# Order of work on each engine in an attention and mixture-of-experts layer: shared pieces first in TensorE's slots, K's second convolution later, the row table in two halves

## The chip, the cores and the metric

The kernel runs on one core of one Trainium2 chip. The metric is device time in microseconds (us) of one execution. TensorE (PE) does the matmuls, VectorE (DVE), ScalarE (ACT) and GpSimd (POOL) the rest, SyncE (SP) issues most DMAs. Each engine runs its own instructions in order and waits on semaphores for the others.

## The reference

One layer of a transformer on two sequences of 2048 tokens with 256 features: attention by a delta rule over chunks of 64 tokens, then two shared experts and the best two of eight routed ones.

```python
q, k, v = silu(causal_conv4(xn @ Wq)), ...          # xn = layernorm(x); q, k scaled to norm 1 per head
A  = einsum('nihd,njhd->nij', k * beta, k)          # per chunk of 64
T  = inverse of (I + strictly lower part of A)
W, U = T @ (k * beta), T @ (v * beta)
u_i = U - W * diag(S);  o = q * diag(S) + rowsum(q * k) * u_i;  S = S + k^T u_i     # over the chunks
x  = x + (o * rsqrt(mean(o * o) + eps) * g) @ Wo
xm = layernorm(x)
shared = sum over 2 experts of gelu(xm @ Wfc^T) @ Wproj^T
top2   = the best two experts by sigmoid(xm @ centroids^T + bias), weights by softmax
return x + xm + shared + sum over top2 of weight * expert(xm)
```

## The kernel before

**Attention.** The 4096 tokens are eight groups of 512. `run_attention` (L281) is called once by each engine with that engine's own functions. It counts steps t from 0 to 11, and in each step 16 slots; in a slot it calls, in this order, `back` for group t-2 (the inverse of the 64x64 blocks, by five updates X <- X + Z, each from a product Y, a transpose XT and a product Z), `tail` for group t-3 (the recurrence over chunks, the norm, the output projection and the router's logits), `front` for group t-1 (projections, convolutions, head sums, transposes of K, the matrix A), `ahead` for group t (the layer norm of the input `xn` and its transposes `xnT`), and then pieces of the shared experts: `down` for group t-5 and `up` for group t-4, for the first seven groups. A step is therefore one walk of every engine through work of four groups; "fed" steps are those with shared pieces (4 to 11). The up pieces lie in slots 8 to 15, the down pieces in slots 1, 3, 5 and 6.

**Names.** On TensorE: L1195 a projection, L1185 the sums over heads (`ssq` of K, `oss` of the output), L1176 the copies of K turned to token order (`tokK0`, `tokK1`), L1169 the transposes of `xn` and others, L1257 Y, L1259 XT, L1264 Z, L1274 and L1283 the recurrence, L1300 the output projection (slot 8, which marks a step in the trace), L1338 and L1349 up (plain and paired), L1358 down, L1394 and L1395 the ranks of the router, L1409 the row table, L1420 the turn of a late tile. On VectorE: L1512 a convolution (three passes), L1561 the update X + Z, L1639 the end of the recurrence's scan, L1693 and L1066 (ScalarE) the low and high half of the hidden layer, L1707 the addition of a shared tile, L1764 the router's mask, L1769 to L1794 the router's positions, L1809 to L1817 the one-hot columns and lanes of the table, L1863 the low half of a late tile (`x_low`), L1848 the low half of a weight piece. GpSimd's L816 squares the output, L862 multiplies the columns of the table. ScalarE's L1052 makes `xn`, L1061 is gelu.

**Late stage.** `late_units` (L242) then orders units: ten of the five early tiles by two shared experts, 36 routed tiles of 256 rows (the first four are paired: their halves may have two experts), a loop over the later ones, and four final shared tiles. For a unit k it calls up of k+1, the turn of the tile after, down of k, and then `spare` and `between`. Routed weights come in 40 pieces of 512 KB through two staging buffers (`wstage`), 16 of them during steps 9 and 10, the others by `LOADS` after each unit. The router's work: the mask (part 0) and the positions (part 1) stand behind step 11's slots, the one-hot rows behind units 0 to 3, and the table's 64 matmuls behind unit 3; from its result GpSimd gathers the routed tiles. The order is written out by hand everywhere; a `Ring` of PSUM banks hands out a bank in the order of the list of fills.

## Time and profile before

| | us |
|---|---|
| median of the runs (3 runs) | 1338.53 (1337.09 to 1343.42) |
| profiled execution | 1338.55 |
| span of its profile | 1336.7 |
| TensorE busy | 1148.4 (86%) |
| VectorE busy | 690.7 (52%) |
| ScalarE busy | 620.2 (46%) |
| GpSimd busy | 370.0 (28%) |

The mean granted clock of TensorE is 0.932 of full speed. The chain of work that ended last is TensorE for 68%, VectorE for 12% and ScalarE for 7% of the span. The attention ends at about 648 us, the first routed tile starts at 778 and the loop ends near 1205. The stretches between two output projections of TensorE, from step 4 to step 8, are 71.0, 69.0, 71.1 and 69.0 us. A timeline row gives the start, the time until the group's last end, engine, line, operation, tiles, shape and count, and in brackets the idle time of the engine just before with what released it.

### The profile page before, as it was taken

To read this page: it belongs to the slowest core of one execution; us is meant where nothing else is said; L and a number is where in the kernel's file an instruction comes from. 1 tells how busy PE (TensorE), PEld (TensorE's weight loads), DVE (VectorE), ACT (ScalarE), POOL (GpSimd) and SP (SyncE) were. 2 spreads that over 40 slices of the span, in tenths; PEclk is the share of its full clock that TensorE was granted. 3 is DMA by queue.
4 is the path that set the end of the run, shared out by engine and by line. 5 is a ranking of instruction groups with operands and counts; after the bars stand their busy time and mean duration, and the time that the engine had idled before them with its cause. 6 is when DMAs were issued, how large, how long until landed. Compare 5 with 4: busy or idle time off the path is not lost.

```text
span 1336.7 us, 25637 instructions
## 1 busy us (share of the span) xinstructions
PE 1148.4 (86%) x9320; PEld 974.2 (73%) x9321; DVE 690.7 (52%) x1193; ACT 620.2 (46%) x1117; POOL 370.0 (28%) x294
## 2 busy tenths in 40 slices
PE   2686868898989899858699989999999999996786
PEld 1465657686868788756589777999999999994664
DVE  2577657575757565674587532333333333333444
ACT  2564445556565656354344553444444444442221
POOL 0225252524252435122012011121111111106542
PEclk9787879899989999988899999999999999997878
DMA  3012020202020102244222511111111111124443
GB/s 120 22 58 63 1 72 1 72 9 72 9 72 9 56 3 93 72 134 119 80 80 64 158 41 37 45 51 50 49 49 47 47 47 54 48 71 144 134 130 103
DMA packets 59528, 86.37 MB, mean 65 GB/s; under 512 B 7232, under 2 KB 49088, under 8 KB 59328
## 3 DMA queue, kind: packets, MB, share of 16 engines
q1 hardware_dynamic: 52160, 65.42, 15.7%
q0 software_dynamic: 7296, 19.93, 5.5%
q8 instruction: 52, 0.85, 0.3%
q14 instruction: 20, 0.16, 0.0%
HBM read 60.16 MB, written 25.17 MB: 64 GB/s over the span
## 4 chain that ended last, share of the span: by engine, by line
PE 68%; DVE 12%; ACT 7%; issue 6%; POOL 3%; DMA 2%; SPq 1%; ACTq 0%; DVEq 0%; POOLq 0%
PE ps L1358 24%; PE ps L1338 22%; PE ps L1195 5%; PE ps L1349 3%; PE ps L1185 2%; PE ps L1257 2%; PE ps L1300 2%; PE ps L1264 2%; DVE W L1512 2%; POOL W L796 2%; PE ps L1169 2%; PE ps L1420 1%; DMA wstage<-in_w_ffn 1%; ACT ps L1061 1%; DVE late_room L1693 1%
## 5 line engine op out<-in xcount | busy, mean ns | idle before, releaser
L1358 PE MATMUL ps<-W,late_room 128*128 (+1 forms) x3264 | 383.7, 276 | 23.3 <-issue 22.3
L1338 PE MATMUL ps<-late_room,W 128*128 128x256 f16 x3072 | 372.0, 282 | 27.0 <-DVE late_room L1863 12.6
L1358 PEld LDWEIGHTS ps<-W,late_room 128*128 128x128 f16 x3264 | 321.9, 99 | 74.7 <-issue 32.2
L1338 PEld LDWEIGHTS ps<-late_room,W 128*128 (+1 forms) x3072 | 309.1, 101 | 77.5 <-issue 13.5
L1061 ACT ACTIVATE ps<-ps 128x512 f32<-128x512 f32 x272 | 158.2, 583 | 420.6 <-PE ps L1338 349.2
L1693 DVE SCALAR_TENSOR_TENSOR late_room<-ps,late_room 128x512 f16<-128x512 f32 x272 | 181.9, 688 | 283.1 <-ACT late_room L1066 270.8
L1066 ACT ACTIVATE late_room<-ps 128x512 f16<-128x512 f32 x272 | 155.9, 596 | 2.5
L1512 DVE SCALAR_TENSOR_TENSOR W<-W 128x512 f32<-128x512 f32 x144 | 113.1, 786 | 15.9 <-ACT W L934 12.5
L1195 PE MATMUL ps<-W 128*128 128x512 f16 x384 | 98.0, 399 | 1.5 <-DVE W L1687 1.5
L915 ACT COPY W<-ps 128x512 f32<-128x512 f32 x112 | 61.1, 589 | 70.9 <-PE ps L1257 40.1
L1169 PE MATMUL ps<-idt,W 128*128 128x128 f32 x256 | 39.6, 302 | 59.6 <-ACT W L1052 31.3
L1169 PEld LDWEIGHTS ps<-idt,W 128*128 128x128 f32 x256 | 30.9, 153 | 64.9 <-issue 20.4
L897 POOL DMA_INDIRECT W<-ys_d,pos_i x64 | 62.1, 970 | 57.1 <-DVE W L1887 18.0
L1912 DVE TENSOR_SCALAR late_room<-ps 128x512 f32<-128x512 f32 x36 | 24.9, 692 | 101.4 <-PE ps L1358 101.4
L1195 PEld LDWEIGHTS ps<-W 128*128 128x128 f16 x384 | 39.3, 106 | 40.7 <-issue 10.1
L1257 PE MATMUL ps<-W 128*128 128x128 f32 x320 | 48.4, 299 | 22.5 <-DVE W L1561 20.5
L1257 PEld LDWEIGHTS ps<-W 128*128 128x128 f32 x320 | 43.8, 210 | 26.8 <-DVE W L1561 23.0
L796 POOL TENSOR_TENSOR W<-W 128x512 f32<-128x512 f32 x40 | 53.1, 1359 | 30.6 <-ACT W L993 30.6
L853 POOL COPY gath<-idx 128x2 int32 x26 | 4.7, 182 | 201.7 <-PE ps L1420 201.7
L840 POOL DMA_INDIRECT late_room<-x2n_d,idx x20 | 19.6, 978 | 141.7 <-PE ps L1420 138.7
L1707 DVE SCALAR_TENSOR_TENSOR late_room<-ps,late_room 128x512 f32<-128x512 f32 x32 | 22.0, 686 | 70.0 <-PE ps L1358 51.5
L840 POOL DMA_INDIRECT late_room<-x2n_d,gath x52 | 49.9, 961 | 28.4 <-POOL gath L853 20.4
(178 smaller groups left out, 1371.7 us busy)
## 6 DMA issues: line engine op xcount, KB each, us to landing
wstage<-in_w_ffn SPq DMA_DIRECT2D x40, 512.0 KB, 3.8
ys_d<-late_room SPq DMA_DIRECT2D x36, 256.0 KB
late_room<-in_x SPq DMA_DIRECT2D x8, 512.0 KB, 4.9
W<-in_x SPq DMA_DIRECT2D x8, 512.0 KB, 4.6
x2n_d<-W SPq DMA_DIRECT2D x8, 512.0 KB, 3.1
base_d<-W SPq DMA_DIRECT2D x8, 512.0 KB, 4.6
late_room<-base_d SPq DMA_DIRECT2D x16, 256.0 KB
acc_d<-late_room SPq DMA_DIRECT2D x12, 256.0 KB
```

Of the source, the lines that this page charges most:

```text
L796: pool.tensor_tensor(CT[:, s - 1], AT, masks[:, s].unsqueeze(1).to_broadcast([P, GT, P]), ALU.mult).then_inc(masked, 1)
L840: pool.indirect_dma_start(out=xg[t.par][:, c], out_offset=None, in_=x2n_d, in_offset=bass.IndirectOffsetOnAxis(ap=rows, axis=0)).then_inc( ...
L897: pool.indirect_dma_start(out=yrow[k % YROWS][:, c], out_offset=None, in_=ys_d, in_offset=bass.IndirectOffsetOnAxis(ap=pos_i[:, c, t:t + 1 ...
L1061: act.activation(up_bank(n, c), up_bank(n, c), ACT.Gelu, scale=1.0 / (X_SCALE * W_SCALE)).then_inc(gelu_done, 1)
L1066: act.activation(hs[b][:, 0, 2 * c:2 * c + 2].rearrange("p f t -> p (f t)"), up_bank(n, c), ACT.Copy, scale=H_SCALE).then_inc(h_high, 1)
L1169: by_tile(ring, n, name, lambda to, k: pe.transpose(to, src[:, k, d * P:(d + 1) * P], idt[:]))
L1195: last = pe.matmul(to, wp[:, hw, d, m * P:(m + 1) * P], xnT[:, hx, d], start=(q == 0), stop=(q == len(parts) - 1))
L1257: by_tile(bk, n, f"Y{s}", lambda to, k: pe.matmul(to, CT[:, s - 1, k], X[b][:, k], start=True, stop=True))
L1338: last = pe.matmul(up_bank(n, c)[:, f * XT:(f + 1) * XT], weight(slot, d, hw, cols), x_halves[:, hx, d], start=(q == 0), stop=(q == len(pa ...
L1358: last = pe.matmul(down_bank(b)[:, c * D:(c + 1) * D], hs[b][:, hh, f, c * P:(c + 1) * P], weight(slot, DB + f // 4, hw, cols), start=(q = ...
L1512: dve.scalar_tensor_tensor(conv_at(m, b), pre[:, m, t:t + GRP], cw[:, m, t:t + 1], conv_at(m, b), ALU.mult, ALU.add).then_inc(conv_step, 1)
L1693: dve.scalar_tensor_tensor(lo, up_bank(n, c), H_SCALE, hi, ALU.mult, ALU.subtract).then_inc(h_low, 1)
```

## The change

1. On TensorE alone, `lead=True`: the shared pieces of a slot come first in it, ahead of `back`, `tail`, `front` and `ahead`.
2. K's second convolution (and its silu) one slot later, so behind the inverse's update of slot 3; projection 5 ahead of the head sums; `tokK0` one slot earlier than `tokK1`, and `tokK1` ahead of projection 1.
3. `xn` on ScalarE from slot 9 to 8; the second transpose of `xn` from slot 10 to 11.
4. SyncE loads the first two early tiles and the nine constants of the router in the last group's turn, behind the last product of that group's inverse, no longer behind the last stores; scratch memory is laid out anew for that.
5. The router's ranks and positions come behind the first late tile's up (`spare(0)`); the table is made in two halves (behind units 2 and 4), each with its own columns, lanes and multiplication, the first half's scratch used again for the second; `LOADS` spreads the weight pieces more evenly.
6. The expert registers of a paired tile are loaded once for up and down.

```diff
-ROUTER_AT = [(0, GROUPS + 3), (7, GROUPS + 3)]
-ROUTER_STEPS = {0: (2,), 1: (3,), 2: (4, 5), 3: (6,)}
+ROUTER_AT = (0, GROUPS + 3)
+ROUTER_STEPS = {0: (2,), 1: (3,), 2: (5,), 3: (4,), 4: (6,)}
-LOADS = [1, 1, 1, 0, 0, 3, 3, 3, 3, 1]
+LOADS = [1, 1, 1, 2, 1, 2, 2, 2, 2, 2]
...
-            for stage, n, last in ((back, t - 2, GROUPS), (tail, t - 3, GROUPS), (front, t - 1, GROUPS), (ahead, t, GROUPS),
-                                   (down, t - 5, FED), (up, t - 4, FED)):
+            own = ((back, t - 2, GROUPS), (tail, t - 3, GROUPS), (front, t - 1, GROUPS), (ahead, t, GROUPS))
+            fed = ((down, t - 5, FED), (up, t - 4, FED))
+            for stage, n, last in (fed + own if lead else own + fed):
...
+                if n == GROUPS - 1:
+                    sp.wait_ge(xn_ready, GT * GROUPS)
+                    load_tile(early_tile(0))
+                    load_tile(early_tile(1))
+                    sp.wait_ge(*bk.full(GROUPS - 1, f"Z{LEVELS - 1}"))
+                    for dst, src in ((scr["rc"], block_tri), (scr["prefc"], pref), (scr["biasc"], bias),
...
-                    silu(3)
...
                 if slot == 4:
+                    silu(3)
+                    project(5)
                     act.wait_ge(*fr.full(n, "ssq"))
                     act.copy(ssq, fr.bank("ssq")[:, 0:GT * NH]).then_inc(fr.empty(n, "ssq")[0], 1)
-                    project(5)
...
-                if slot == 9:
+                if slot == 8:
                     act.wait_ge(nmr_ready, n + 1)
...
                 if slot == 4:
+                    project(5)
                     pe.wait_ge(squares, DB * (n + 1))
                     head_sums(fill(fr, n, "ssq"), sqK).then_inc(fr.sem_full, 1)
-                    project(5)
                 if slot == 5:
                     project(0)
+                    turn_out(fr, n, "tokK0", Kr, 0)
                 if slot == 6:
+                    turn_out(fr, n, "tokK1", Kr, 1)
                     project(1)
-                    for h in range(2):
-                        turn_out(fr, n, f"tokK{h}", Kr, h)
...
-            run_attention(front, back, tail, ahead, down=down_piece, up=up_piece, extra=rank_at)
+            run_attention(front, back, tail, ahead, down=down_piece, up=up_piece, lead=True)
...
-                slots = [slot_of(t, c) for c in range(XB)] if paired(t) else [slot_of(t, e)] * XB
+                slots = pair_slots[t.i] if paired(t) else [slot_of(t, e)] * XB
...
+            def spare(k):
+                if k == 0:
+                    rank_rows()
...
-                if slot in (1, 2):
-                    convolve(CONV_ORDER[slot - 1])
+                if slot in (1, 3):
+                    convolve(CONV_ORDER[slot // 2])
...
             def split(k):
+                if k == 0:
+                    router(1)
```

VectorE in step 3, slots 2 to 4, before: the end of the recurrence's scan (L1617 to L1639), the second convolution (L1512), the update of slot 3 (L1561), the statistics of the input (L1482).

```order
L1617 TENSOR_TENSOR W<-W 128x1024
L1620 TENSOR_TENSOR W<-W 128x16
L1622 TENSOR_TENSOR W<-W 128x16
L1635 TENSOR_TENSOR W<-W,ps 128x16
L1639 SCALAR_TENSOR_TENSOR W<-W 128x16
L1512 SCALAR_TENSOR_TENSOR W<-W 128x512 x3
L1561 TENSOR_TENSOR W<-W,ps 128x512
L1482 BN_STATS W<-late_room 128x6 x4
```

After (L1629 to L1651 the scan, L1573 the update, L1523 the convolution, L1493 the statistics):

```order
L1629 TENSOR_TENSOR W<-W 128x1024
L1632 TENSOR_TENSOR W<-W 128x16
L1634 TENSOR_TENSOR W<-W 128x16
L1647 TENSOR_TENSOR W<-W,ps 128x16
L1651 SCALAR_TENSOR_TENSOR W<-W 128x16
L1573 TENSOR_TENSOR W<-W,ps 128x512
L1523 SCALAR_TENSOR_TENSOR W<-W 128x512 x3
L1493 BN_STATS W<-late_room 128x6 x4
```

The second convolution has gone from ahead of the update of slot 3 to behind it.

TensorE in step 5, slots 8 to 12, before: the output projection (L1300), up pieces (L1338), Z (L1264), A (L1229), edges (L1238), the transposes of `xn` (L1169, eight in a row), the start of the inverse (L1244).

```order
L1300 MATMUL ps<-W 128x256 x8
L1338 MATMUL ps<-late_room,W 128x256 x12
L1264 MATMUL ps<-W 128x128 x4
L1229 MATMUL ps<-W 128x128 x8
L1338 MATMUL ps<-late_room,W 128x256 x12
L1238 MATMUL ps<-W 128x8 x2
L1169 MATMUL ps<-idt,W 128x128 x8
L1338 MATMUL ps<-late_room,W 128x256 x12
L1244 MATMUL ps<-idt,W 128x128 x4
L1338 MATMUL ps<-late_room,W 128x256 x12
```

After, from the first up piece of slot 8 on (L1345; L1264 is now Y, L1271 Z, L1307 the output projection, L1236 A, L1245 edges, L1176 transposes):

```order
L1345 MATMUL ps<-late_room,W 128x256 x12
L1264 MATMUL ps<-W 128x128 x4
L1266 MATMUL ps<-idt,W 128x128 x4
L1307 MATMUL ps<-W 128x256 x8
L1345 MATMUL ps<-late_room,W 128x256 x12
L1271 MATMUL ps<-W 128x128 x4
L1236 MATMUL ps<-W 128x128 x8
L1345 MATMUL ps<-late_room,W 128x256 x12
L1245 MATMUL ps<-W 128x8 x2
L1176 MATMUL ps<-idt,W 128x128 x4
L1345 MATMUL ps<-late_room,W 128x256 x12
L1251 MATMUL ps<-idt,W 128x128 x4
L1176 MATMUL ps<-idt,W 128x128 x4
L1345 MATMUL ps<-late_room,W 128x256 x12
```

Each up piece of 12 matmuls now stands ahead of the slot's own work, and the eight transposes are parted in two by a piece.

TensorE at the end of the attention and in the first late tile, before: the last down pieces (L1358), the ranks (L1394, L1395), the first tile's turn (L1420), up of units 0 and 1 (L1338, 96 matmuls), the next turn, down of unit 0.

```order
L1358 MATMUL ps<-W,late_room 128x256 x96
L1394 MATMUL ps<-W 128x256
L1395 MATMUL ps<-W 128x256
L1420 MATMUL ps<-idt,late_room 128x128 x4
L1338 MATMUL ps<-late_room,W 128x256 x96
L1420 MATMUL ps<-idt,late_room 128x128 x4
L1358 MATMUL ps<-W,late_room 128x256 x48
```

After (L1365 down, L1423 turn, L1345 up, L1401 and L1402 the ranks):

```order
L1365 MATMUL ps<-W,late_room 128x256 x96
L1423 MATMUL ps<-idt,late_room 128x128 x4
L1345 MATMUL ps<-late_room,W 128x256 x48
L1401 MATMUL ps<-W 128x256
L1402 MATMUL ps<-W 128x256
L1345 MATMUL ps<-late_room,W 128x256 x48
L1423 MATMUL ps<-idt,late_room 128x128 x4
L1365 MATMUL ps<-W,late_room 128x256 x48
```

The ranks stand between the up of unit 0 and that of unit 1, behind the turn and no longer ahead of it.

## Rows read from the trace of the kernel before

**Rows 1.** Busy time by stretch: us, engines busy (x), PEclk, DMA share, GB/s

```profile
294.00:363.00 69.00, 62.62 (x487) 52.68 (x486) 45.24 (x90) 41.31 (x78) 25.10 (x13) 0.98 0.12 39
363.00:434.00 71.00, 64.08 (x486) 53.25 (x485) 45.19 (x87) 41.14 (x77) 27.64 (x13) 0.95 0.12 38
...
660.10:778.30 118.20, 109.30 (x996) 96.68 (x996) 81.32 (x104) 62.79 (x105) 15.38 (x8) 0.97 0.32 92
778.30:1205.00 426.70, 423.23 (x3947) 377.56 (x3948) 147.87 (x224) 181.52 (x339) 73.99 (x102) 1.00 0.16 49
```

**Rows 2.** TensorE's timeline, steps 1 to 4: start, us, what, [idle before <-releaser]

```profile
38.45 3.58 PE L1185 MATMUL ps<-W 128*128 128x2 f32 x16 [3.18 <-ACT W L927]
...
135.45 2.08 PE L1257 MATMUL ps<-W 128*128 128x128 f32 x8 [8.04 <-DVE W L1561]
...
152.93 0.66 PE L1176 MATMUL ps<-idt,W 128*128 128x128 f32 x4 [1.76 <-ACT W L934]
...
157.27 1.16 PE L1257 MATMUL ps<-W 128*128 128x128 f32 x8 [1.05 <-DVE W L1561]
...
168.95 0.66 PE L1169 MATMUL ps<-idt,W 128*128 128x128 f32 x4 [2.30 <-ACT W L1052]
...
202.35 2.07 PE L1257 MATMUL ps<-W 128*128 128x128 f32 x8 [6.78 <-DVE W L1561]
```

**Rows 3.** Timelines of VectorE (steps 3, 6) and GpSimd (step 3)

```profile
130.50 4.30 DVE L1512 SCALAR_TENSOR_TENSOR W<-W 128x512 f32<-128x512 f32 x3
...
337.47 2.32 DVE L1512 SCALAR_TENSOR_TENSOR W<-W 128x512 f32<-128x512 f32 x3
...
131.91 2.34 POOL L816 TENSOR_TENSOR W<-W 128x1024 f32<-128x1024 f32 x1 [8.39 <-ACT W L1018]
```

**Rows 4.** TensorE's timeline in fed steps (5, 6 and 9)

```profile
304.24 0.66 PE L1169 MATMUL ps<-idt,W 128*128 128x128 f32 x4 [0.99 <-ACT W L1052]
...
307.31 0.66 PE L1169 MATMUL ps<-idt,W 128*128 128x128 f32 x4 [2.42 <-DVE W L1687]
...
307.81 2.60 PE L1338 MATMUL ps<-late_room,W 128*128 128x256 f16 x12
...
355.81 0.66 PE L1176 MATMUL ps<-idt,W 128*128 128x128 f32 x4 [1.01 <-ACT W L934]
...
568.99 1.48 PE L1338 MATMUL ps<-late_room,W 128*128 128x256 f16 x12 [2.36 <-DVE late_room L1693]
```

**Rows 5.** ScalarE's timeline in step 5

```profile
296.26 1.28 ACT L1061 ACT_TABLE_LOAD   x1
...
302.11 2.07 ACT L1052 ACTIVATE W<-late_room,W 128x256 f32<-128x256 f32 x4
```

**Rows 6.** TensorE's timeline, end of the attention and first late tile

```profile
599.82 3.57 PE L1185 MATMUL ps<-W 128*128 128x2 f32 x16 [7.95 <-POOL W L816]
...
650.24 0.67 PE L1394 MATMUL ps<-W 128*128 128x256 f32 x2 [1.88 <-DVE W L1764]
...
660.13 12.02 PE L1338 MATMUL ps<-late_room,W 128*128 128x256 f16 x96 [8.34 <-DVE late_room L1863]
```

**Rows 7.** SyncE's queue: issues of routed weight pieces, and of constants

```profile
585.11 16.09 SPq L663 DMA_DIRECT2D wstage<-in_w_ffn  x3
...
636.54 0.47 SPq L705 DMA_DIRECT2D W<-in_block_tri  x1
```

**Rows 8.** VectorE and GpSimd while the row table is made

```profile
682.58 4.63 DVE L1817 TENSOR_TENSOR W<-W 128x1024 f16<-128x1024 f32 x4
...
701.16 8.95 DVE L1817 TENSOR_TENSOR W<-W 128x1024 f16<-128x1024 f32 x4
...
697.73 9.03 POOL L862 TENSOR_TENSOR W<-W 128x2304 f16<-128x2304 f16 x2 [69.29 <-DVE W L1811]
```

**Rows 9.** TensorE's timeline, first routed tiles

```profile
778.32 8.55 PE L1349 MATMUL ps<-late_room,W 128*128 128x128 f16 x96 [4.60 <-issue]
...
802.12 5.43 PE L1358 MATMUL ps<-W,late_room 128*128 x48 [0.97 <-issue]
```

147 lines of the change are left out of this document (74 added, 73 removed).

## The prediction

> **What bounds the kernel now.** First the busy time of each engine by stretch [rows 1]. TensorE has 62.62 of 69.00 us in one step of the attention that carries shared work, 109.30 of 118.20 us between the first late tile and the first routed one, and 423.23 of 426.70 us in the routed loop. So three quarters of the span are TensorE's work, and only its idle time and its clock can be won. Then the timelines, with what ended each idle time: TensorE in the first steps [rows 2], what it waited for on VectorE and GpSimd [rows 3], TensorE in fed steps [rows 4], ScalarE there [rows 5], TensorE where the attention ends [rows 6], SyncE's issues [rows 7], the engines that make the row table [rows 8], and the first routed tiles [rows 9]. Times are of the profiled execution: span 1336.7, with what lies around it 1338.55 us, which is the median of the runs (1338.53), so the sum is made against 1338.55.
>
> **The change, part by part.**
>
> *A. Steps 1 to 4, before shared work fills TensorE.* In step 3 TensorE waits 8.04 us for the update of the inverse (L1561) before its second product Y; in step 4 it is 6.78 [rows 2]. VectorE has the update queued behind K's second convolution, which takes 4.30 us there, because GpSimd's product L816 (2.34 us) runs in the same time; without such company it takes 2.32 [rows 3]. The change puts the convolution behind the update: 4.3 - 0.1 = 4.2 us come back in each of the two steps. The copy of K that tokK1 waits for (1.76 us in step 3; step 4 has the same) now has another projection ahead of it on TensorE, and the wait of 1.05 us for the next update [rows 2] follows from it: up to 2.8 more. Step 3: 4.2 + 2.8 = 7.0, less 0.2 for hand-overs, 6.8. Step 4: the same less some 1.3, since the squares of K that the head sums need now come behind the later convolution; 5.5. Step 1: projection 5 goes into the 3.18 us that the head sums wait for ScalarE [rows 2]; its own copy on ScalarE now stands ahead of that work, an estimate of 1.2: 2.0. Step 2 has only small waits of that kind: 1. The normalised input (ScalarE's xn) goes from slot 9 to 8, ahead of the copy that TensorE's next product frees: the 2.30 us wait of step 3 [rows 2] goes, 2.0 taken; in steps 1 and 2 GpSimd's masks end last there, no gain. Sum A: 6.8 + 5.5 + 2.0 + 1 + 2.0 = 17.3 us. From below: the update no earlier in either step, 17.3 - 8.4 - 1.9 for what follows from it = 7. From above: all waits named, 8.04 + 6.78 + 1.76 x 2 + 1.05 x 2 + 2.30 = 22.7, taken as 22.
>
> On the 4.30 us the Trainium skill, "SBUF — State Buffer", section "Who interferes with whom", says that VectorE and GpSimd share one pair of ports under an exclusive lock. By that rule the moved convolution will pay the 2 us again wherever L816 still meets it, and the trace agrees with the lengthening, 4.30 against 2.32; in fed steps, where the two did not meet, it is a new cost. That is inside the next part's bounds either way.
>
> *B. Four fed steps (5 to 8, some 70 us each, told from one attention product to the next).* The pieces of the shared expert lead each slot on TensorE, so they fill the waits behind which they stood: 0.99 and 2.42 us (the two transposes of xn) and three of about 1.0 us behind ScalarE, of which one stands [rows 4]; 6.4 us a step. What they push back comes late instead. (1) The head sums: a down piece of 24 matmuls (under 3 us, since 12 take 1.48 [rows 4]) now stands ahead of the update's product, and with it of the scan that VectorE runs ahead of the convolution, and the convolution now falls in GpSimd's product; I take 2.8, about the piece itself. (2) The third up piece needs its bank back from VectorE's low half of the hidden layer; that stands behind ScalarE's xn (2.07 us, now in the slot ahead) and the table load for gelu (1.28 us) [rows 5], 3.35 together, less 0.25 of ScalarE's idle time: 3.1. (3) 0.7 at small hand-overs. Together 6.6, so the waits cancel. Then the clock. In the step from 294 TensorE was granted 0.98 of full speed, in the one from 363 only 0.95, and it took 2.0 us longer [rows 1]; the 12 matmuls behind the 2.42 us wait took 2.60 us, where 12 others took 1.48 [rows 4]. That is the level of 1.2 GHz against 2.4 in part of them. With that wait broken into small ones I expect all four steps like the better: two steps gain 2.0, less 1 for what is left: +3. Bounds: a low clock behind a new 3 us wait in every step, what the step from 363 lost (0.05 x 71.0 = 3.5) less what the better one lost (0.02 x 69.0 = 1.4) and a little of the waits, 2.5 a step: -10; (1) at half, 4 x 1.4 = 5.6 beside the +3: +9.
>
> *Step 8 to the start of 9:* a chain of statistics, GpSimd, a store and a weight load ends there; the change does not touch it: 0.
>
> *C. Steps 9 and 10.* The head sums wait 7.95 us for GpSimd's L816 while the next down pieces, 48 matmuls or at least 5.4 us [rows 9], stand behind them. Led by the pieces, that wait is filled, 7.5; small waits on the hidden layer's low half give 1: 8.5. SyncE now issues two tile loads and nine constants there, ahead of routed weight pieces 9 to 11: 11 x 0.47 = 5.2 us. These pieces were issued from 585.11 on, over 16.09 us, as their two staging buffers came free [rows 7], so only the first is moved, and its split on ScalarE and VectorE stands two slots later: nothing. If that split were held, VectorE's in-order queue behind it would be, with the scan that the 7.95 us end on: 8.5 - 5.2 = 3 is the lower bound. SyncE's added wait, for the last product of the inverse, holds nothing: the residual's load that it stands behind starts after that. Upper bound 11.
>
> *D1. The first late tile.* Ahead of its 96 up matmuls TensorE now waits 1.88 us (for the router's mask) and 8.34 us (for x_low, which VectorE makes behind the router's positions) [rows 6]. Both routines move behind the tile, and the constants come long before, so nothing holds x_low but the turn itself: 10.2 less 1.5 for a turn, its two copies and the hand-over, 8.7 (7 to 10).
>
> *D2. Between the first late tile and the first routed one* 8.9 us of 118.20 are idle [rows 1]. What moved here must find room on VectorE: the positions, short operations that fill most of the 8.34 us above, now stand ahead of the second tile's x_low (I take 1.6 us late), and each table half has a lane group that runs beside GpSimd's multiplication: four operations took 8.95 us beside it, 4.63 alone [rows 8]. Both groups now meet it, so one more 4.3 us; per half I count 3.1 ahead of a tile's hidden layer (8.95 less the 5.43 of one down [rows 9], less 0.4 that the queue is ahead) and, an estimate, a third of it ahead of the next x_low, 1.1. The wait ahead of the first routed tile (4.60 us, [rows 9]) stays near 5, since its last pieces and registers are loaded as before. 1.6 + 3.1 + 1.1 + 3.1 + 1.1 + 5 = 15 against 8.9: about 6 more, less 1 as the pieces are spread more evenly: -5. Bounds -12 (every operation of both halves on the path) and 0.
>
> *E. Paired tiles.* Three of the four have a down whose registers are loaded again (0.97 us of issue, two others alike [rows 9]); loaded once, 3 x 0.97 = 2.9 (0 to 3). The loop (423.23 of 426.70 busy) and the end gain nothing.
>
> Sum: 17.3 + 3 + 0 + 8.5 + 8.7 - 5 + 2.9 = 35.4; 1338.55 - 35.4 = 1303 us.
>
> **The rivals.**
>
> *R1, low clock in the fed steps.* B ends at its lower bound -10, all else as forecast: 1303 + 13 = 1316. For it: 12 matmuls behind a 2.42 us wait took 2.60 us [rows 4]; I expect new waits of about 3. Against it: behind a wait of 2.36 at 568.99 twelve took 1.48 [rows 4]. The Trainium skill, "TensorE: Matmul & The Clock Gate", section "What's actually happening", puts it so: the throttled state is the default and activity releases it. By that rule the filled waits speak for the forecast, and a wait that is moved and not removed speaks for R1; the rows show both outcomes.
>
> *R2, VectorE bounds the table.* D2 ends at -12: 1303 + 7 = 1310. For it: 8.95 us of lanes beside GpSimd [rows 8]. Against: TensorE has a full down piece queued between.
>
> *R3, no new waits.* B at +9 and D2 at 0: 1303 - 6 - 5 = 1292. For it: VectorE and ScalarE are idle for a third of a fed step (45.24 and 41.31 of 69.00 us [rows 1]).
>
> *R4, slower.* In each of the seven fed steps the late third up piece drops the clock until the step ends: five of 16 slots stand behind it, some 20 of the 62.62 us of TensorE's work [rows 1], and 12 matmuls of which part ran at the lower level took 2.60 us instead of 1.48 [rows 4]. It decides from 35.4 / 7 = 5 us a step; at 8 a step it is 1303 + 56 = 1359.
>
> *R5, the change does not do what it says.* The update is no earlier, since the matmuls ahead of it end later or GpSimd holds VectorE in any order: A ends at 7: 1303 + 10 = 1313.
>
> **How the numbers follow.** Forecast 0.59, R1 0.12, R3 0.12, R2 0.08, R5 0.05, R4 0.04. The likeliest is 1303. The bounds of the terms together (A 7 to 22, B -10 to +9, C 3 to 11, D1 and D2 -5 to 10, E 0 to 3) would not all fall on one side; the range takes in R1, R2, R3 and R5, with 5 to 7 us beyond R1 and R3 for the terms that miss beside them: 1286 to 1321. Only R4 and such misses that pile up are left out. Some 0.5%, 6.7 us, is about what a measurement of this kernel can tell from no change: faster than that needs less than 1332, which all but R4 and a piling up of lower ends reach: faster 0.90, same 0.06, slower 0.04.
>
> **What would show it.** In the profile after: the wait for the inverse's second update near 4 in step 3 and 3 in step 4, and none of 1.76 for K's copy (A); in fed steps a wait of about 2.8 at the head sums and about 3 at the third up piece, with a clock of 0.97 or better (B; 0.95 or less is R1, near 0.85 R4); no 7.95 at the head sums of step 10 (C); the first late up straight behind the last down piece (D1); some 123 us from there to the first routed tile (D2; 130 is R2, 118 R3); no issue gaps of 0.97 (E). The forecast is wrong if the steps 5 to 8 come out over 71 us, or if the first four steps gain less than 10.

## The result and the profile after

The changed kernel's median is 1306.36 us (1300.87 to 1310.96, ten runs), beside 1342.13 us (1335.31 to 1347.45, ten runs) of the kernel before: a ratio of 0.974 (0.972 to 0.977), faster. Its profiled execution took 1303.44 us, with a span of 1301.6; against the 1338.55 us of before that is 35.1 us less. The forecast was 1303 us and a sum of 35.4. Of what it is made the table tells: the time in us between marks on TensorE, one line for each profiled execution. P4 and P8 are the output projections of steps 4 and 8, D11 the first down piece of step 11, R the first routed up.

| kernel | start to P4 | P4 to P8 | P8 to D11 | D11 to R | R to end | span |
|---|---|---|---|---|---|---|
| before | 222.97 | 280.01 | 134.73 | 140.61 | 558.4 | 1336.7 |
| changed | 211.16 | 277.65 | 123.22 | 134.85 | 554.7 | 1301.6 |
| e1 no lead | 209.75 | 284.14 | 133.92 | 137.97 | 553.8 | 1319.6 |
| e2 convolution back | 209.38 | 283.32 | 123.40 | 134.86 | 553.0 | 1304.0 |
| e3 xn back | 207.19 | 274.98 | 122.56 | 134.86 | 553.0 | 1292.6 |
| e4 router first | 211.58 | 280.44 | 123.16 | 142.15 | 552.8 | 1310.1 |
| e5 head sums later | 207.24 | 258.68 | 123.19 | 137.88 | 556.1 | 1283.1 |
| e6 before, lead alone | 222.88 | 302.27 | 125.35 | 145.03 | 559.7 | 1355.2 |
| e7 late mix | 209.96 | 279.65 | 122.10 | 134.05 | 554.7 | 1300.5 |
| e8 hidden layer first | 212.16 | 284.18 | 127.70 | 134.87 | 552.7 | 1311.6 |
| e9 e5 with e3 | 206.62 | 260.83 | 123.13 | 134.84 | 555.6 | 1281.0 |
| e10 best | 205.31 | 260.11 | 121.09 | 134.07 | 554.6 | 1275.2 |
| e11 before, lead and K's order | 208.59 | 284.75 | 125.12 | 144.62 | 559.7 | 1322.8 |

How far a stage of one profiled execution can be trusted: from P4 to P8 the changed kernel, e4 and e7 run the same code and took 277.65, 280.44 and 279.65 us; to P4 they took 211.16, 211.58 and 209.96; from D11 to R it is 134.84 in e9 and 137.88 in e5. Some 3 us a stage can't be told from nothing.

*Where the 35.1 us came from.* To P4 11.8; one up piece more (some 1.3 us) now stands ahead of P4, so 13.1 for like work. (To the start of step 5 it is 18.4, but the second half of step 4 has up pieces and belongs to B as the prediction counts it.) P4 to P8 2.4. P8 to D11 11.5, less that piece 10.2. D11 to the first late up (22.42 us before, 12.49 after) 9.9. From there to the first routed up -4.2. Behind it 3.7.

Busy time by stretch of the kernel after (us, engines busy, PEclk, DMA share, GB/s), three fed steps, the late stage and the routed loop (for [rows 1]: 69.00, 71.00, 118.20 and 426.70 us):

```profile
280.00:349.00 69.00, 62.70 (x488) 52.46 (x487) 46.51 (x90) 41.74 (x77) 24.56 (x13) 0.98 0.12 39
349.00:418.00 69.00, 62.97 (x490) 53.04 (x489) 46.39 (x87) 42.35 (x78) 26.73 (x13) 0.98 0.13 39
418.00:489.00 71.00, 65.21 (x484) 54.78 (x483) 44.11 (x80) 41.53 (x76) 23.22 (x12) 0.93 0.10 31
624.50:746.90 122.40, 107.69 (x1001) 95.81 (x1002) 91.17 (x134) 64.30 (x106) 15.84 (x8) 1.00 0.31 93
746.90:1172.00 425.10, 424.77 (x3967) 380.28 (x3968) 149.50 (x227) 183.14 (x342) 75.87 (x104) 0.99 0.16 50
```

PEclk is the granted clock as a share of full speed. The step that had been granted 0.95 now has 0.98 and takes 68.4 us, but the last of the four is granted 0.93; the late stage has 1.00 instead of 0.97.

TensorE's timeline after in steps 2, 3, 4 and 6 (for [rows 2] and [rows 4]):

```profile
103.32 0.66 PE L1251 MATMUL ps<-idt,W 128*128 128x128 f32 x4 [4.18 <-DVE W L1559]
...
126.18 2.07 PE L1264 MATMUL ps<-W 128*128 128x128 f32 x8 [3.84 <-DVE W L1573]
...
185.94 2.08 PE L1264 MATMUL ps<-W 128*128 128x128 f32 x8 [2.56 <-DVE W L1573]
...
191.68 2.63 PE L1192 MATMUL ps<-W 128*128 128x2 f32 x16 [1.22 <-ACT W L934]
...
196.03 3.41 PE L1192 MATMUL ps<-W 128*128 128x2 f32 x16
...
199.30 2.72 PE L1202 MATMUL ps<-W 128*128 128x512 f16 x6
...
293.06 1.48 PE L1345 MATMUL ps<-late_room,W 128*128 128x256 f16 x12 [2.85 <-DVE late_room L1705]
...
327.71 2.17 PE L1192 MATMUL ps<-W 128*128 128x2 f32 x16 [2.85 <-ACT W L934]
...
329.75 4.21 PE L1365 MATMUL ps<-W,late_room 128*128 128x256 f16 x24
```

The waits for the inverse's second update fell from 8.04 and 6.78 [rows 2] to 3.84 and 2.56, as forecast. But two things are new. In step 4 the head sums (L1192) wait 1.22 us, and from there TensorE is slow: 3.41 us for sums that take 1.84 elsewhere, 2.72 for a projection that takes 1.46. And in step 2 the inverse's start (L1251) waits 4.18. In fed steps there are the forecast waits of 2.85 at the head sums (327.71) and one of 2.85 at an up piece (293.06); that piece is the fourth, not the third.

VectorE's timeline after in step 6, ahead of those head sums, and GpSimd's:

```profile
321.83 4.50 DVE L1523 SCALAR_TENSOR_TENSOR W<-W 128x512 f32<-128x512 f32 x3
```

```profile
322.65 2.35 POOL L824 TENSOR_TENSOR W<-W 128x1024 f32<-128x1024 f32 x1 [11.97 <-ACT W L1025]
```

The convolution meets GpSimd's product there and takes 4.50 us (2.32 before, [rows 3]). The Trainium skill, "SBUF — State Buffer", section "Who interferes with whom", speaks of one port pair that VectorE and GpSimd lock against each other; the trace agrees, in a new place.

TensorE's timeline after, end of the attention to the routed tiles (for [rows 6] and [rows 9]):

```profile
565.12 2.78 PE L1365 MATMUL ps<-W,late_room 128*128 128x256 f16 x24
...
568.33 5.40 PE L1365 MATMUL ps<-W,late_room 128*128 128x256 f16 x48
...
581.67 3.58 PE L1192 MATMUL ps<-W 128*128 128x2 f32 x16 [7.95 <-POOL W L824]
...
624.52 5.42 PE L1345 MATMUL ps<-late_room,W 128*128 128x256 f16 x48 [1.42 <-DVE late_room L1876]
...
644.50 5.41 PE L1345 MATMUL ps<-late_room,W 128*128 128x256 f16 x48 [2.79 <-DVE late_room L1876]
...
668.78 2.18 PE L1412 MATMUL ps<-W 128*128 128x144 f16 x32 [2.70 <-DVE W L1830]
...
746.88 8.58 PE L1356 MATMUL ps<-late_room,W 128*128 128x128 f16 x96 [4.87 <-issue]
...
769.58 5.40 PE L1365 MATMUL ps<-W,late_room 128*128 x48
```

The head sums of the output still wait 7.95 us (581.67), to the hundredth. The first late up (624.52) waits 1.42 us, no longer 1.88 and 8.34. New waits stand at the second late tile (2.79) and at both halves of the table (2.70 each). The gap of 0.97 ahead of the paired tile's down is gone (769.58).

### The profile page after: what moved, and what is told of

It is laid out like the page before. It is cut to its first block, busy times and chain, and to the rows that moved or that the text cites. A ratio compares the mean times of both kernels' runs of the same rounds, so it can differ in the third digit from the quotient of the medians.

```text
span 1301.6 us, 25625 instructions
## 1 busy us (share of the span) xinstructions
PE 1145.5 (88%) x9320; PEld 974.1 (75%) x9321; DVE 698.0 (54%) x1195; ACT 622.2 (48%) x1117; POOL 365.4 (28%) x294
## 4 chain that ended last, share of the span: by engine, by line
PE 68%; DVE 18%; ACT 6%; issue 5%; POOL 2%; SPq 0%; DMA 0%; DVEq 0%; ACTq 0%; POOLq 0%
PE ps L1365 25%; PE ps L1345 23%; DVE W L1523 4%; PE ps L1202 4%; PE ps L1192 3%; PE ps L1356 3%; PE ps L1264 2%; DVE late_room L1705 2%; PE ps L1271 2%; PE ps L1423 2%; DVE W L1615 1%; PE ps L1325 1%; POOL W L804 1%; PE ps L1307 1%; DVE W L1861 1%
## 5 line engine op out<-in xcount | busy, mean ns | idle before, releaser
L1365 PE MATMUL ps<-W,late_room 128*128 (+1 forms) x3264 | 384.9, 277 | 21.1 <-issue 20.8
L1345 PE MATMUL ps<-late_room,W 128*128 128x256 f16 x3072 | 366.8, 279 | 37.4 <-DVE late_room L1705 21.3
L1365 PEld LDWEIGHTS ps<-W,late_room 128*128 128x128 f16 x3264 | 324.5, 100 | 69.8 <-issue 27.4
L1345 PEld LDWEIGHTS ps<-late_room,W 128*128 (+1 forms) x3072 | 304.4, 100 | 87.8 <-DVE late_room L1705 26.5
L1523 DVE SCALAR_TENSOR_TENSOR W<-W 128x512 f32<-128x512 f32 x144 | 122.0, 849 | 8.3 <-ACT W L941 4.9
L1202 PE MATMUL ps<-W 128*128 128x512 f16 x384 | 101.6, 409 | 1.5 <-DVE W L1699 1.5
L939 ACT ACTIVATE W<-ps 128x512 f32<-128x512 f32 x48 | 28.5, 593 | 78.0 <-PE ps L1202 77.1
L1176 PE MATMUL ps<-idt,W 128*128 128x128 f32 x256 | 39.0, 295 | 29.5 <-ACT W L1059 20.9
L1192 PE MATMUL ps<-W 128*128 128x2 f32 x256 | 39.1, 283 | 24.2 <-ACT W L934 16.2
L1192 PEld LDWEIGHTS ps<-W 128*128 128x128 f32 x256 | 38.6, 238 | 28.7 <-ACT W L934 20.5
L1264 PE MATMUL ps<-W 128*128 128x128 f32 x320 | 48.3, 298 | 10.7 <-DVE W L1573 9.1
L1176 PEld LDWEIGHTS ps<-idt,W 128*128 128x128 f32 x256 | 31.5, 154 | 32.9 <-issue 20.5
```

The lines of the kernel that those rows point to most:

```text
L1176: by_tile(ring, n, name, lambda to, k: pe.transpose(to, src[:, k, d * P:(d + 1) * P], idt[:]))
L1192: last = pe.matmul(dst[:, at:at + P // HD], src[:, d, k * P:(k + 1) * P], headsel, start=True, stop=True)
L1202: last = pe.matmul(to, wp[:, hw, d, m * P:(m + 1) * P], xnT[:, hx, d], start=(q == 0), stop=(q == len(parts) - 1))
L1264: by_tile(bk, n, f"Y{s}", lambda to, k: pe.matmul(to, CT[:, s - 1, k], X[b][:, k], start=True, stop=True))
L1345: last = pe.matmul(up_bank(n, c)[:, f * XT:(f + 1) * XT], weight(slot, d, hw, cols), x_halves[:, hx, d], start=(q == 0), stop=(q == len(pa ...
L1365: last = pe.matmul(down_bank(b)[:, c * D:(c + 1) * D], hs[b][:, hh, f, c * P:(c + 1) * P], weight(slot, DB + f // 4, hw, cols), start=(q = ...
```

## The experiments

**e1, the changed kernel without the lead.**

```diff
-            run_attention(front, back, tail, ahead, down=down_piece, up=up_piece, lead=True)
+            run_attention(front, back, tail, ahead, down=down_piece, up=up_piece)
```

> The changed kernel with TensorE's shared pieces behind each slot's own work again, all else as changed. Own theory: in the fed steps 5 to 8 the pieces only trade waits (6.4 us of old waits come back, the waits of 2.85 at the head sums and at an up piece shrink), so these steps change by under 4 us in all, while steps 9 and 10 lose what the leading pieces filled, 6 to 10: about 1312 on the scale where the changed kernel's profiled run took 1303.4. Rival 1: lead carries the fed steps and C, over 1320. Rival 2: lead brings nothing beyond the later convolution, 1305 or less.

1323.62 us (1321.38 to 1327.86), 0.986 (0.980 to 0.992) of before. The lead is worth 17 us here, and most of it not in steps 5 to 8: 6.5 us from P4 to P8 (3.7 against e4's), 9.4 from P8 to D11 (10.7 less the up piece that the lead takes ahead of P8), and 3.1 late, within the spread. So part C of the prediction, more than B, is what the lead buys; my own sum of 1312 fell short of it.

**e2, K's second convolution (and its silu) back in slot 2, all else as changed.**

```diff
-                if slot in (1, 3):
-                    convolve(CONV_ORDER[slot // 2])
+                if slot in (1, 2):
+                    convolve(CONV_ORDER[slot - 1])
```

> The changed kernel with K's second convolution (and its silu) ahead of the inverse's update of slot 3 again. Own theory: steps 3 and 4 lose about 4.2 us each at the update (wait before the second Y back to 7 or 8), and in fed steps what the head sums win by the earlier convolution (about 1.7) the update loses, so about 1303.4 + 9 to 13 = 1312 to 1316. Rival: the head sums' wait of 2.85 in each fed step is the convolution's alone; then four or five fed steps gain about 4 each with the clock behind it, and the sum is 1292 to 1298.

1306.20 us (1304.90 to 1306.78), 0.972 (0.966 to 0.978): the same as the changed kernel, so both forecasts fell. P4 comes 1.8 us *earlier* (within the spread) although the update is waited for 7.70 and 6.77 us again; from P4 to P8 5.7 us are lost, of which up to 3 are spread. The 8.4 us that the prediction gave the later convolution in steps 3 and 4 are not there. TensorE's timeline of e2 in a fed step:

```profile
326.21 1.64 PE L1264 MATMUL ps<-W 128*128 128x128 f32 x8 [4.15 <-DVE W L1573]
...
328.49 2.28 PE L1202 MATMUL ps<-W 128*128 128x512 f16 x6
...
330.61 1.84 PE L1192 MATMUL ps<-W 128*128 128x2 f32 x16
...
332.31 2.78 PE L1365 MATMUL ps<-W,late_room 128*128 128x256 f16 x24
```

The update is waited for (4.15 us), but the head sums are not, and the projection and the sums behind run in 2.28 and 1.84 us. The later convolution takes away a wait for the update and makes one at the head sums, since the squares of K come behind it.

Ahead of P4 the same trade can be followed from Y to Y. In step 2 the head sums of the changed kernel wait 0.80 us (81.00), those of e2 (78.56) don't, and the projection behind takes 2.77 us instead of 1.46; so TensorE leaves that place 4.2 us later than in e2, having come to it 1.5 later. (Behind the same wait it is 2.77 and 2.46 in e4 and e7 too, but 1.46 in e3.) In step 3 the shorter wait only makes this good: Y starts at 126.18 in the changed kernel and at 126.17 in e2. In step 4 the update brings 4.2 us, and the head sums and the slow matmuls behind them take 6.4.

**e3, the normalised input back in slot 9.**

```diff
-                if slot == 8:
+                if slot == 9:
                     act.wait_ge(nmr_ready, n + 1)
```

> The changed kernel with ScalarE's xn in slot 9 again. The prediction's step: the up piece's wait of 2.85 us in each fed step comes from xn and gelu's table load on ScalarE ahead of the low half; then it falls to under 1 and five steps gain about 2 each, less 2.0 for step 3: about 1296. Rival, from the changed kernel's VectorE rows: the low half stands behind VectorE's own statistics and masks (3.9 us in a row), so the wait falls by at most the 1.25 us that VectorE was idle ahead of them, xn's own transposes come late again, and the time is within 3 of 1303 or up to 1307.

1298.33 us (1294.44 to 1299.94), 0.966 (0.961 to 0.972): 8 us *faster* than the changed kernel; in the profiled executions 4.0 us of it are ahead of P4 and 2.7 (within the spread) from P4 to P8. The prediction had the move of xn as a gain of 2.0 in step 3 and nothing in steps 1 and 2. ScalarE and VectorE of the changed kernel in step 2, and then TensorE of e3 there and at the fourth up piece of a fed step:

```profile
95.99 2.07 ACT L1059 ACTIVATE W<-late_room,W 128x256 f32<-128x256 f32 x4
...
97.97 1.04 ACT L1090 ACTIVATE W<-wstage 128x1024 f16<-128x1024 f32 x1
```

```profile
99.04 1.23 DVE L1735 SCALAR_TENSOR_TENSOR W<-wstage,W 128x1024 f16<-128x1024 f32 x1 [2.63 <-ACT W L1090]
```

```profile
97.38 1.12 PE L1176 MATMUL ps<-idt,W 128*128 128x128 f32 x4 [2.30 <-ACT W L1059]
...
98.29 1.06 PE L1251 MATMUL ps<-idt,W 128*128 128x128 f32 x4
...
288.12 2.74 PE L1345 MATMUL ps<-late_room,W 128*128 128x256 f16 x12 [1.18 <-DVE late_room L1705]
```

With xn (95.99, 2.07 us) ahead, ScalarE comes to the high half of a shared weight piece (L1090) only at 97.97. VectorE is idle 2.63 us for it, since its low half (L1735) comes next in its queue; behind that stand the update and the masks (L1559, at 102.40), and behind those the start of the inverse, which waits 4.18 us. In e3 it waits for nothing (98.29), and only 2.30 us are waited for xn's transposes. In fed steps the fourth up piece waits 1.18 us instead of 2.85, but the transposes of xn ahead of it wait 0.99 again.

What this is worth is less than the 4.0 us. From the Y ahead of these rows to the Y behind them the changed kernel takes 14.47 us (92.88 to 107.35) and e3 13.39: 1.1 us. Another 3.6 us e3 has won before, and there the head sums wait 0.80 us in both; behind that wait the granted clock was 0.74 in the changed kernel (80.5 to 87.0) and 1.00 in e3 (78.0 to 85.0). That xn's place made this difference of the clock is not shown.

**e4, the router's positions ahead of the first late tile again** (`rank_rows()` and `router(1)` back in step 11).

```diff
+                if (slot, t) == (7, GROUPS + 3):
+                    router(1)
...
-                if k == 0:
-                    router(1)
```

> The changed kernel with the router's ranks and positions ahead of the first late tile again (constants still loaded early, table still in halves). Own theory: the waits ahead of the first late tile come back, 8 to 10 us, and the second tile's x_low is free of them, 2 to 3 us won: about 1303.4 + 7 = 1310. Rival: with the constants early the positions are done by the time the tile's turn is, so nothing is lost, 1301 to 1304.

1310.67 us (1309.39 to 1312.83), 0.975 (0.969 to 0.981).

```profile
635.40 13.20 PE L1345 MATMUL ps<-late_room,W 128*128 128x256 f16 x96 [8.28 <-DVE late_room L1881]
```

As my theory had it: the wait for x_low is back, 8.28 us beside 8.34 [rows 6]. D11 to the first late up takes 20.22 us instead of 12.49, 7.7 lost; from there to the routed tile 121.9 us instead of 122.4, so the positions cost the second tile little where they now stand.

**e5, the head sums of K one slot later, behind projection 0.**

```diff
                 if slot == 4:
                     project(5)
-                    pe.wait_ge(squares, DB * (n + 1))
-                    head_sums(fill(fr, n, "ssq"), sqK).then_inc(fr.sem_full, 1)
                 if slot == 5:
                     project(0)
+                    pe.wait_ge(squares, DB * (n + 1))
+                    head_sums(fill(fr, n, "ssq"), sqK).then_inc(fr.sem_full, 1)
```

(ScalarE's copy moves with it, and the bank in the list of fills.)

> The changed kernel with the head sums of K (and ScalarE's copy of them) one slot later on TensorE, behind slot 5's down piece and projection 0. Own theory: the wait of 2.85 us at the head sums in each fed step is filled by that piece, and the stretch at the lower clock behind it (24 matmuls in 4.2 to 4.5 us instead of 2.78) goes with it: about 4 us in each of steps 5 to 8 and 5 in step 4, so 1303.4 - 20 = 1284. Rival: GpSimd's power and the scaling of K come later by as much, the wait moves to projection 1 or the copies of K, and the time is 1297 or more.

1284.04 us (1283.05 to 1284.87), 0.956 (0.953 to 0.959), what my theory gave. A fed step takes 64.9 us instead of 69. TensorE's timeline of e5:

```profile
250.86 2.78 PE L1365 MATMUL ps<-W,late_room 128*128 128x256 f16 x24
...
254.37 1.84 PE L1192 MATMUL ps<-W 128*128 128x2 f32 x16
```

The head sums wait for nothing and take 1.84 us, the down piece before them 2.78 instead of 4.21. So a wait of 2.85 us had cost 4 to 5 a step: itself, and the slow matmuls behind it. P4 too is 3.9 us earlier; 2.3 of it are between the output projections of steps 3 and 4 (60.28 us instead of 62.60), where the changed kernel has the wait of 1.22 and the slow rows behind it.

**e6, the kernel before with the lead alone.**

```diff
-            for stage, n, last in ((back, t - 2, GROUPS), (tail, t - 3, GROUPS), (front, t - 1, GROUPS), (ahead, t, GROUPS),
-                                   (down, t - 5, FED), (up, t - 4, FED)):
+            for stage, n, last in ((down, t - 5, FED), (up, t - 4, FED), (back, t - 2, GROUPS),
+                                   (tail, t - 3, GROUPS), (front, t - 1, GROUPS), (ahead, t, GROUPS)):
```

> The kernel before with only TensorE's leading pieces. The prediction's step: in fed steps old and new waits cancel (within 4), steps 9 and 10 gain 8 to 10: 1338.6 - 10 = 1328. Rival, from the run without lead (18 us longer than the changed kernel): lead is worth some 18 us here too, 1320. Second rival: without the later convolution the leading pieces only move waits, 1335 or more.

1358.84 us (1357.04 to 1362.73), 1.013 (1.010 to 1.016): *slower* than before, which no theory had. P8 to D11 gains 9.4 us (8.1 without the up piece that went ahead of P8), much as in e1, but the four steps from P4 to P8 lose 22.3. TensorE's timeline of e6, to be set beside that of e2 above (L1258 is Y, L1186 the head sums, L1196 the projection, L1359 down):

```profile
346.70 2.08 PE L1258 MATMUL ps<-W 128*128 128x128 f32 x8 [4.15 <-DVE W L1562]
...
349.42 3.41 PE L1186 MATMUL ps<-W 128*128 128x2 f32 x16
...
352.70 2.72 PE L1196 MATMUL ps<-W 128*128 128x512 f16 x6
...
355.21 2.99 PE L1359 MATMUL ps<-W,late_room 128*128 128x256 f16 x24
```

Busy time of e6 in the stretch of the head sums and the projection:

```profile
349.42:355.40 5.98, 5.98 (x24) 4.29 (x24) 1.93 (x3) 0.76 (x2) 2.28 (x1) 0.50 0.00 1
```

In the kernel before, no Y of these four steps waits at all: the wait itself is new, made by the lead. Against e2 the wait is the same 4.15 us, and so are the groups behind it; only the projection stands behind the head sums here and ahead of them in e2. From the start of Y to the end of the down piece it is 11.50 us here (355.21 + 2.99 - 346.70) and 8.88 in e2 (332.31 + 2.78 - 326.21), of which 0.44 are in Y itself. The head sums, 16 tiny matmuls, run in 3.41 us and the projection in 2.72 where e2 has 1.84 and 2.28. The granted clock in their stretch was 0.50 of full speed, the lower level of 1.2 GHz, and it is 0.50 there in each of the four steps. That the order of the two groups is behind this, e11 tests.

**e7, two edits of the late stage:** one weight piece's split two slots later in step 10 (and the next piece's one slot later), and the table's multiplication on VectorE, no longer on GpSimd.

```diff
+EARLY_AT = {({1: 3, 3: 4}.get(slot, slot) if t == GROUPS + 2 else slot, t): p for (slot, t), p in EARLY_AT.items()}
...
-                pool.tensor_tensor(hot, hot, scr["tilec"].unsqueeze(2).to_broadcast([P, TTOK, IDX_COLS]),
-                                   ALU.mult).then_inc(cols_hot, 1)
...
+                    dve.tensor_tensor(hot, hot, r["tilec"].unsqueeze(2).to_broadcast([P, TTOK, IDX_COLS]),
+                                      ALU.mult).then_inc(cols_hot, 1)
```

> The changed kernel with two edits in stages of their own. In step 10 the low half of routed piece 8 leaves VectorE's slot 1, ahead of the recurrence's scan, for slot 3 (piece 9 slot 4): if the wait of 7.95 us at the head sums of the output is the end of that VectorE chain, it falls to about 5, and the attention ends 3 us earlier; if it is GpSimd's product alone, it stays. In the row table VectorE multiplies the columns instead of GpSimd: if the lanes (8.46 us for four) are lengthened by GpSimd's company, they fall to 4.6 and each half gains 1 to 1.5 us behind a 2.5 us product; if not, each half loses 2.5. Own theory: 1303.4 - 5.5 = 1298; rival: 1304 to 1309.

1301.52 us (1300.51 to 1306.01), 0.970 (0.966 to 0.974), too near the changed kernel to be told from it; the rows tell more. VectorE and GpSimd of e7:

```profile
570.11 1.97 DVE L1608 COPY W<-W 128x2 f32<-128x2 f32 x1
...
661.74 2.56 DVE L1825 TENSOR_TENSOR W<-W 128x2304 f16<-128x2304 f16 x1
...
664.22 4.62 DVE L1829 TENSOR_TENSOR W<-W 128x1024 f16<-128x1024 f32 x4
```

```profile
569.01 3.04 POOL L820 TENSOR_TENSOR W<-W 128x1024 f32<-128x1024 f32 x1 [11.16 <-DVE W L1599]
```

And VectorE of the changed kernel in the same places:

```profile
569.52 3.02 DVE L1861 SCALAR_TENSOR_TENSOR W<-wstage,W 128x1024 f16<-128x1024 f32 x1
...
572.46 0.15 DVE L1612 COPY W<-W 128x2 f32<-128x2 f32 x1
...
660.26 8.46 DVE L1830 TENSOR_TENSOR W<-W 128x1024 f16<-128x1024 f32 x4
```

Without GpSimd beside them the lanes take 4.62 us instead of 8.46, and with the product (2.56) on VectorE the table is waited for 1.46 us instead of 2.70, twice: 2.5 us. The split (L1861) that stood beside GpSimd's product took 3.02; taken away, the next operation, a copy of two columns, is held in its stead: 1.97 us, not 0.15, until 572.08, where GpSimd's product (569.01 and 3.04) ends at 572.05. So the wait of 7.95 fell only to 6.99. The section of the Trainium skill that was named above has it that whoever comes second waits for the whole of the first; these rows agree.

**e8, one low half of the hidden layer ahead of the statistics and masks on VectorE** (in the step's slot 9, behind the update).

```diff
-                if slot >= UP_SLOT:
+                if slot >= UP_SLOT and not (slot == UP_SLOT + 1 and n + 2 < GROUPS):
...
+                if slot == UP_SLOT + 1 and 0 <= n - 2 < FED:
+                    low(N_SH * (n - 2), 0, 1)
```

> The changed kernel with VectorE's second low half of the hidden layer ahead of its statistics and masks in slot 9 (for six of the seven fed groups). Own theory, from VectorE's rows: the up piece's wait of 2.85 us is VectorE's order (3.9 us of statistics and masks ahead), so it falls under 0.5, of which the masks and statistics that now end later give back about two thirds: about 1 us in each of five steps, 1298. Rival: the wait is ScalarE's xn and table load ahead of gelu; then it stays above 2 and the time is 1303 or more.

1314.24 us (1313.37 to 1316.05), 0.979 (0.976 to 0.982): 8 us slower than the changed kernel, where my own sum had 5 us less. TensorE's timeline of e8:

```profile
222.31 1.48 PE L1345 MATMUL ps<-late_room,W 128*128 128x256 f16 x12 [0.38 <-DVE late_room L1707]
...
295.11 0.66 PE L1251 MATMUL ps<-idt,W 128*128 128x128 f32 x4 [1.76 <-DVE W L1559]
...
296.69 1.11 PE L1176 MATMUL ps<-idt,W 128*128 128x128 f32 x4 [0.92 <-DVE W L1701]
...
297.60 2.67 PE L1345 MATMUL ps<-late_room,W 128*128 128x256 f16 x12
```

The up piece's wait of 2.85 us is 0.38 now, so it was VectorE's order that made it, as I had said; but the masks come later, the inverse's start waits 1.76 and the transposes 0.92 us, and the up piece behind runs its 12 matmuls in 2.67 us, not 1.48. From the output projection to the router's logits e8 takes 21.9 us in each of the four steps, the changed kernel 21.39, 20.78, 20.77 and 21.61 (and 22.76 in one of e4's, where 12 matmuls behind the same 2.85 took 2.74): two waits of 2.68 in sum cost some 0.8 us a step more than the one of 2.85 had. That is 3 of the 8 us; where the others are was not followed.

**e9, e5 and e3 together.**

> The changed kernel with the head sums of K one slot later and ScalarE's xn back in slot 9. If the two costs are separate, the gains add: 1284 less 6 to 9 is 1275 to 1278. Rival: with xn back the up piece's wait takes up what the head sums gave, or the clock falls again behind the split waits: 1282 or more.

1283.06 us (1280.97 to 1285.68), 0.955 (0.950 to 0.961). e5's 22 us and e3's 8 don't add: beside e5, xn's move wins 0.6 us to P4 and loses 2.2 from P4 to P8, within the spread. The 1.1 us of step 2 (14.47 against 13.39) are there beside e5 too; the 3.6 us ahead of them are not.

**e11, the kernel before with the lead and K's order** (point 2 of the change without the later convolution and silu: projection 5 ahead of the head sums, `tokK0` and `tokK1` apart).

```diff
                 if slot == 4:
+                    project(5)
                     pe.wait_ge(squares, DB * (n + 1))
                     head_sums(fill(fr, n, "ssq"), sqK).then_inc(fr.sem_full, 1)
-                    project(5)
                 if slot == 5:
                     project(0)
+                    turn_out(fr, n, "tokK0", Kr, 0)
                 if slot == 6:
+                    turn_out(fr, n, "tokK1", Kr, 1)
                     project(1)
-                    for h in range(2):
-                        turn_out(fr, n, f"tokK{h}", Kr, h)
```

> The kernel before with the leading pieces and with K's order of the change (projection 5 ahead of the head sums, the two copies of K one slot apart and ahead of projection 1), but with K's second convolution and xn where they were. Lead alone took 1358.8, 75 us in a fed step. If K's order is what makes the lead bearable, fed steps fall to 70 or 71 and the time to about 1358.8 - 20 = 1339 or less. Rival: the later convolution is needed for that; fed steps stay at 74 or more, 1350 or more.

1326.98 us (1324.68 to 1332.50), 0.989 (0.983 to 0.995). Against e6, K's order is worth 32 us: 14.3 to P4 and 17.5 from P4 to P8. To P4 it gives more (14.4 us against before) than the whole change does (11.8). TensorE's timeline of e11, in the place shown of e6:

```profile
328.17 2.08 PE L1258 MATMUL ps<-W 128*128 128x128 f32 x8 [4.15 <-DVE W L1563]
...
330.90 2.45 PE L1196 MATMUL ps<-W 128*128 128x512 f16 x6
...
333.18 1.84 PE L1186 MATMUL ps<-W 128*128 128x2 f32 x16
```

Busy time of e11 in the stretch of the head sums:

```profile
333.20:335.00 1.80, 1.80 (x19) 1.79 (x18) 0.05 (x1) 1.18 (x2) 0.00 (x0) 1.00 0.00 0
```

Between e6 and e11 only K's order differs. Behind the same wait of 4.15 us the projection now comes first and takes 2.45 us, and the head sums behind it 1.84 instead of 3.41, at a granted clock of 1.00, the level of 2.4 GHz. It is so in all four steps, behind the same waits (3.68, 4.15, 3.68, 4.15): from Y to the end of the down piece e6 takes 12.17, 11.50, 11.38 and 10.51 us, e11 9.77, 9.49, 7.21 and 8.87. That is 2.6 us a step of the 4.4 between the two. Another 1.35 are waits that the second part of K's order takes away: in e6 the second copy of K waits 1.01 us in each step and the next Y 0.34, in e11 neither waits. So against e11 e6's loss is K's order's doing, by both its parts.

**e12, registers of a paired tile loaded twice again.**

```diff
-                slots = pair_slots[t.i] if paired(t)
+                slots = [slot_of(t, c) for c in range(XB)] if paired(t)
```

> The changed kernel with the expert registers of the paired tiles loaded again for down. The prediction's step: three waits of issue of about 0.97 us come back behind the first routed tiles, 2.9 us (3.8 by the two traces), between the first routed tile and the loop's end; all stages before that unchanged. Rival: nothing visible, the gain there was a tile's order.

One execution, 1316.54 us, with earlier stages longer, so only the stretch that the edit touches is read.

```profile
778.34 5.43 PE L1365 MATMUL ps<-W,late_room 128*128 x48 [0.91 <-issue]
```

From the first routed up to the first unpaired one it takes 60.50 us, beside 56.75 in the changed kernel and 60.52 before. Three issue gaps (0.91, 0.90, and 1.00 at a third tile) are back, and 3.75 us with them.

**e10, a better version:** the changed kernel with e5, e3 and both edits of e7.

> As the run before it, with piece 8's low half behind the scan and the table's columns multiplied on VectorE. Expected 3 to 4 us less than that: 1272 to 1274; the rival, that the late part's gain is lost again at the weight pieces, gives no difference.

1278.26 us (1277.02 to 1280.03), 0.952 (0.947 to 0.956) of before, 28 us below the changed kernel and the best of all here. It is 4.8 us below e9, by as much as e7 lies below the changed kernel; the 1272 to 1274 expected had counted on e3's gain. Busy time by stretch of e10, a fed step:

```profile
260.00:325.00 65.00, 60.43 (x482) 51.18 (x480) 46.82 (x89) 41.28 (x76) 23.54 (x14) 1.00 0.13 42
```

A fed step takes 65.0 us at a clock of 1.00. Over its whole span e10 was granted 0.953 of full speed, the changed kernel 0.936, the kernel before 0.932.

## Why the prediction came out right, and where it did not

The sum, 35.4 us, was met by 35.1, but by errors that cancel, so it is no proof of its parts.

*A (17.3 forecast, 13.1 measured)* failed in mechanism, in two steps, and was too high by 4.2 us. "The change puts the convolution behind the update: 4.3 - 0.1 = 4.2 us come back in each of the two steps": the wait shrank by 4.2 in both, and yet e2, without it, reaches P4 as early. The step took the shorter wait for time won; the head sums inherited the delay, and slow matmuls stood behind them: in step 2, so that step 3's Y starts no earlier than in e2, and in step 4, where 6.4 us went for the 4.2. I had seen that the squares come later and allowed 1.3 us for it, in step 4 alone. That the xn move gives 2.0 in step 3, and that "in steps 1 and 2 GpSimd's masks end last there, no gain", was the other miss: in step 2 it loses 1.1 us (e3), since xn holds up ScalarE's high half of a weight piece, and with it VectorE's queue ahead of the masks. In step 3 the inverse's start waits 1.90 us for the masks in place of the 2.30: from the output projection to the next step's first Y it is 20.33 us against e3's 20.48, so 0.15 is won there and not 2.0. What the prediction gave K's copies and projection 5, 2.8 in steps 3 and 4 and 3 in steps 1 and 2, was too low (8.6 in sum): e11 gets 14.4 us from K's order and the lead, without the two others, and the lead alone gets 0.1 (e6). That the three errors come to no more than 4.2 is luck.

*B (+3 forecast, +2.4 measured)* was right in size, within the spread of a stage. New wait (1), at the head sums, came as written, 2.85 for 2.8, and e5, which takes it away, wins 18.97 us in the four steps. New wait (2) was 2.85 for 3.1, but the piece and the cause were wrong: it is the fourth, and what makes it late is VectorE, which has statistics and masks ahead of the low half (e8). ScalarE's xn, to which I gave it, explains part (e3: 1.18 left, with 0.99 back at xn's transposes).

That "all four steps like the better" held for three of them; the last was granted 0.93 and took 71.33 us. So *R1* came in one step of four, and what it rests on, a low clock behind a new wait of 3 us, is there: e5 won 4.7 us a step, of which the wait is 2.85. The Trainium skill, "TensorE: Matmul & The Clock Gate", section "What's actually happening", calls the throttled state the default that activity lifts. The rows agree and add that the order of work behind the wait counts: 11.50 against 9.49 us behind equal waits of 4.15 (e6, e11). *R4* did not come, but e6 loses 5.6 us a fed step against before, more than the 5 from which R4 decides: with K's old order the lead would have brought R4's loss in these steps, by a new wait for the update and the slow matmuls behind it, and not by the third up piece.

*C (8.5 forecast, 10.2 measured)* missed in mechanism. The step "led by the pieces, that wait is filled, 7.5" did not happen. TensorE's timeline before, step 10:

```profile
586.03 0.60 PE L1283 MATMUL ps<-W 128*128 128x24 f32 x4 [2.61 <-DVE W L1591]
```

TensorE waited 2.61 us there for VectorE's L1591, then ran 48 down matmuls, then waited the 7.95. After, one down piece of 24 (565.12) stands ahead of that correction and fills its wait, 48 down matmuls (568.33) come behind it as before, and then the 7.95; the chain from there through VectorE's scan and GpSimd's product is as long as it was (18.34 us from the recurrence's first product, L1281, to the head sums, 18.35 before). So the piece that I saw fill the long wait filled the short one. The rest of the gain is in step 9 and in the up pieces of step 10; e1 (9.4 for like work) and e6 (8.1) show that the lead made most of it, so the size came near for a wrong reason.

*D1 (8.7)* measured 9.9 and e4 shows the cause; the wait that is left is 1.42 for 1.5, and the term left out the ranks' matmuls ahead of the tile, 22.42 - 10.65 - 1.88 - 8.34 = 1.55 us with the turn before and 12.49 - 10.64 - 1.42 = 0.43 after, so 1.1 more. *D2 (-5)* measured -4.2: the table waits 2 x 2.70, the second x_low 2.79, the first routed tile 4.87 instead of 4.60; e7 shows that GpSimd's company is what makes the lanes long. *E (2.9)* measured 3.8 (e12): each gap costs 1.25 us and not the 0.97 that the row shows. *R2*, *R3* and *R5* did not come: neither did the stretch of the table end at -12 or 0, nor the fed steps at +9, and the update was earlier; A, at 13.1, lies between R5's 7 and the forecast's 17.3, for the other reasons above.

What stays open: what the earlier tile loads and constants are worth by themselves, whether two halves of the table beat one, and whether the later convolution is worth keeping on top of e5. None of these was tried. Open too is what of e3's 8 us belongs to xn, beyond the 1.1 us of step 2, and why e8 loses 8 us and not 3.

## What to carry to other kernels

A wait that gets shorter is not time won until the next wait on the same chain has been looked at: price a moved step in the queue of every engine that runs it (here xn on ScalarE, the squares behind the convolution, the masks behind the low half). Where a wait of TensorE can't be avoided, try long matmuls first behind it and the tiny ones later (e6 against e11: 2.6 us a step). And measure the parts of a bundle apart and together: one part here cost 8 us (e3) and nothing beside another edit (e9), another was worth nothing (e2), and the lead loses 1.3% (e6) or wins as much (e1 against the changed kernel) depending on what stands with it.
